# A decoder layer on eight cores: the mixer's products in plain fp32, splits only for the folded q, k and v weights

## The chip, the cores and the metric

The kernel runs on the 8 cores of one Trainium2 chip. Each core computes 2 of the 16 sequences with all the weights; no core talks to another. The metric is the device time of the slowest core in microseconds (us), as the median of several executions. The engines of a core are TensorE (PE: matmul, with the weight load shown apart as PEld), VectorE (DVE), ScalarE (ACT), GpSimd (POOL) and SyncE (SP), whose queue issues all DMAs here.

## What is computed

The reference is one post-norm decoder layer in fp32, with x and ctx of shape (16, 128, 256). The parts that the change and the prediction speak of:

```python
# mixer
qkv = rms(x) @ w_qkv.T;  q, k, v = split(qkv, 3);  q = rms(q);  k = rms(k)
w = exp(k)
y = sigmoid(q) * (cumsum(w * v) / (cumsum(w) + 1e-06))
u, g = split(y @ w_swiglu.T, 2)
x = layernorm(x + (x + u * silu(g) @ w_out.T))
# attention: 16 q and 16 qx heads, 8 k/v heads from x, 8 kx/vx heads from ctx, fp8-rounded inputs
q, k, v, qx = (fp8_roundtrip(ln(x) / in_scale) * in_scale) @ w.T * w_scale   # per kind
kx, vx = split(ctx @ w_kv_x.T, 2);  q, k, qx, kx = per-head layer norms
x = layernorm(x + (x + fp8_linear(concat(attn(q, k, v), attn(qx, kx, vx)))))
# feed-forward with top-2 LoRA experts
x = layernorm(x + (x + ffn(x)))
```

## The kernel before

Everything stays on chip; only weights stream in. They come as chunks of 128 x 1024 fp32 (512 KB; qkv has 768 columns, low 528), in the order of the table `CHUNKS`: qkv 0 and 1, kx 0, vx 0, kx 1, vx 1, ug 0 and 1, out 0, ug 2 and 3, out 1, then k 0, q 0, v 0, k 1, v 1, q 1, q 2, q 3, then proj and q 4 to 7 alternating, the rest of proj and the feed-forward's. SyncE issues them in this order (`load_weights`) into `raw`, a ring of 10 slots; the load of a chunk waits until the chunk 10 places ahead of it has been split, or, if that one is used whole, until its last product has been made.

**Split products.** A float32r matmul reads 4-byte numbers at reduced precision in one pass; a plain fp32 matmul stands in the trace as two records for each product, a float32r one as one. The kernel before uses split products in the mixer, the context projections and the q, k, v projections. A number is written as high + low, both float32r. ScalarE makes the high part (`split_high`, L316; `keep_high` for turned activations, L379; `hidden_high`, L887). The low part is raw minus high: GpSimd makes it for kx 0 and 1, ug 1 to 3, out 0 and 1 (`split_low`, L324); VectorE for qkv, vx, ug 0 and all q, k, v chunks (`split_low_dve`, L332), for turned activations (`keep_low`, L383) and for the hidden values (`hidden_low`, L1123). In the mixer and the context each product is then three matmuls (`three`): high x high, low x high, high x low. The q, k and v chunks are "folded": high and low also take the scales `fold` in, in two pieces of 512 columns. Their other factor `xq` is a rounded fp8 value that needs no low part, so their products are two matmuls (L557); proj and the feed-forward's weights are used whole, in plain fp32 (L604, L767, L803, L811). Split chunks live in a ring of 9 slots.

**Order of the work.** The order on each engine is written out by hand; the engines meet at semaphores.

- Start: ScalarE squares x, GpSimd makes the root (`rms_root`), VectorE xn; TensorE turns xn and ctx (L355) and makes qkv (L645), 2 sequences of 768 columns by 2 chunks. ScalarE's queue: highs of qkv, turned x and ctx, highs of kx 0, vx 0, kx 1, squares of the first sequence's q and k (L855), high of vx 1, squares of the second, then after GpSimd's root (L1016 to L1027) the exponentials (L870).
- TensorE makes three context products (`cross`, L660, of eight; one is 2 chunks by 512 columns), waits for VectorE's `w_wv` (L1108), makes the running sums `cum` with the triangular matrix `upto` (L669, two plain fp32 products of 512 columns), four more context products, the turn of y, and the last. VectorE makes y from the sums (L1112 to L1116).
- The loop over 8 hidden chunks k ("the loop"): TensorE makes ug(k), four products of 256 columns (L686), and then out(k-2), two products of 256 columns (L698). ScalarE: silu(k), high of hid(k-1), one chunk's high. VectorE: hid(k) (L1131), low of hid(k-1), for k < 4 the statistics of one kx item (L443), for 3 <= k < 7 one folded low (k 0, q 0, v 0, k 1). GpSimd, when its lows are done and all kx statistics there, runs `context_norm`: two roots (L463, L464) and, for four kx items, two operations on 128 x 512 (L512, L513); behind it stands the layer norm's root `ln_root` (L416).
- Then the first layer norm (L1139 to L422), the low of v 1 on VectorE, the turn of xn, ScalarE's four scaled copies fy (L908), of which VectorE makes the rounded xq (`steps_of`, first instruction L1148, and `round_off`), the projections, the head norms with their roots on GpSimd (`head_root`, L463 to L475), and 16 attention units n (4 heads of one sequence each): scores (L574), row maximum (L1203), exponentials (L938), turned probabilities, L604's output product three units later. The lows of q 1 and q 2 stand between the head statistics before unit 0, that of q 3 in unit 0, those of q 4 to q 7 in units 1, 3, 5, 7; the highs of q 5 to q 7 in units 0, 2, 4.
- `stay_busy` (L361) is filler on TensorE. Last comes the feed-forward, with the last sum on z at L1363.

## Time and profile before

| | us |
|---|---|
| median of 3 runs (lowest to highest) | 230.05 (229.57 to 232.21) |
| the profiled execution | 230.46 |
| its span, slowest core (core 2) | 228.7 |
| spans of cores 0 to 3 | 228.0, 227.4, 228.7, 226.7 |
| spans of cores 4 to 7 | 227.4, 225.0, 226.0, 228.6 |
| TensorE, VectorE, ScalarE, GpSimd busy | 191.7, 155.6, 125.0, 108.2 |

The profile records one execution. A span goes from a core's first instruction to its last; the rest of the execution's time lies around it. Busy times add the instructions of an engine, and say nothing of what waits for what: for that one reads the chain (followed back from the last instruction, at each step to what released it) and the timelines, in which a bracket gives the idle time ahead of an instruction and who ended it. Unless another core is named, all rows are core 2's. A matmul's record is longer than its share of the array, since matmuls are pipelined; the distance from one start to the next is what it costs.

### The profile page before, as it was taken

Reading aid. Unit: us, or ns where it says so; the run is one execution under the profiler, and the core shown is the slowest. Engines: PE = TensorE matmul, PEld = TensorE weight load, DVE = VectorE, ACT = ScalarE, POOL = GpSimd, SP = SyncE. Lnnn points to the kernel's source line nnn. Section 1 sums busy time; section 2 is a strip of 40 time slices with the busy share of each in tenths; the row PEclk is TensorE's granted clock in tenths of the full one; section 3 lists DMA queues with packets and bytes.
Section 4 is the critical chain, followed back from the end, with each engine's and each line's share of the span. In section 5 each row is a group of like instructions: output and inputs, shape, how many; then the busy total and the mean of one; then the engine's idle time right before and its main releaser. Section 6 shows DMA issues by size and latency. Waiting matters only on the chain.

```text
span 228.7 us, 3366 instructions; the slowest of 8 cores (225.0 to 228.7 us)
## 1 busy us (share of the span) xinstructions
PE 191.7 (84%) x1073; PEld 163.0 (71%) x1073; DVE 155.6 (68%) x360; ACT 125.0 (55%) x328; POOL 108.2 (47%) x125
## 2 busy tenths in 40 slices
PE   0596899794978985988989899999987989899990
PEld 0484488794966775777979798888876877677770
DVE  0672495999489799789999996866459447322154
ACT  4566578688493849995947475756440034131200
POOL 3064466599707675647575757485440100212121
PEclk9999699998599998899999999999999999999997
DMA  6999925966020220200414031502000000000001
GB/s 167 285 317 355 337 81 156 332 213 196 29 92 0 92 71 25 92 1 3 130 55 128 14 128 56 187 1 92 0 4 0 0 0 3 0 0 0 0 3 46
DMA packets 6208, 21.09 MB, mean 92 GB/s; under 512 B 688, under 2 KB 816, under 8 KB 6192
## 3 DMA queue, kind: packets, MB, share of 16 engines
q1 hardware_dynamic: 6192, 20.89, 28.5%
q8 instruction: 9, 0.15, 0.3%
q14 instruction: 7, 0.06, 0.1%
HBM read 20.62 MB, written 0.26 MB: 91 GB/s over the span
## 4 chain that ended last, share of the span: by engine, by line
PE 26%; POOL 23%; issue 19%; DVE 13%; ACT 10%; DMA 5%; SPq 2%; POOLq 0%; DVEq 0%; ACTq 0%
POOL fsum L1054 7%; POOL head_rstd L464 7%; DMA raw<-in_vx 5%; POOL probs L1048 4%; PE region L767 4%; PE p_last L604 2%; PE region L698 2%; PE region L803 2%; DVE hidt_low L1123 2%; PE region L660 2%; PE region L686 2%; ACT probs L938 2%; PE turn L355 2%; PE cum L361 2%; DVE split_low L332 2%
## 5 line engine op out<-in xcount | busy, mean ns | idle before, releaser
L604 PE MATMUL p_last<-raw,catq 128*128 128x256 f32 x128 | 31.2, 386 | 4.6 <-DVE catq L1226 4.6
L1048 POOL TENSOR_TENSOR probs<-probs,precip 128x512 f32<-128x512 f32 x16 | 17.2, 1078 | 31.8 <-DVE precip L1207 31.8
L604 PEld LDWEIGHTS p_last<-raw,catq 128*128 128x128 f32 x128 | 23.1, 190 | 9.3 <-DVE catq L1226 6.8
L938 ACT ACTIVATE probs<-cum,negmax 128x128 f32<-128x128 f32 x64 | 22.6, 374 | 5.8 <-DVE negmax L1203 5.0
L324 POOL TENSOR_TENSOR split_low<-raw,split_high 128x1024 fp32r<-128x1024 f32 x7 | 17.8, 2552 | 16.4 <-ACT split_high L316 16.4
L332 DVE SCALAR_TENSOR_TENSOR split_low<-raw,fold,split_high 128x512 fp32r<-128x512 f32 x24 | 24.3, 1049 | 0.0
L945 ACT ACTIVATE pt<-turn 128x512 f32<-128x512 f32 x16 | 9.7, 604 | 24.7 <-PE turn L355 24.6
L1071 POOL TENSOR_TENSOR part<-act,weight 128x256 f32<-128x256 f32 x8 | 6.0, 754 | 29.7 <-ACT act L989 18.7
L557 PE MATMUL region<-split_high,xq 128*128 128x512 f32 x38 | 16.9, 444 | 2.8 <-DVE xq L1176 2.8
L1203 DVE TENSOR_REDUCE negmax<-cum 128x4 f32<-128x512 f32 x16 | 11.0, 687 | 11.9 <-PE cum L574 11.9
L464 POOL TENSOR_TENSOR head_rstd<-head_rstd,half_neg 128x8 f32<-128x8 f32 x10 | 17.1, 1711 | 0.8
L1054 POOL TENSOR_TENSOR fsum<-fy,fstep 128x512 f32<-128x512 bf16 x14 | 17.5, 1247 | 0.0
L316 ACT ACTIVATE split_high<-raw,fold 128x512 fp32r<-128x512 f32 x24 | 16.0, 729 | 0.0
L557 PE MATMUL region<-split_low,xq 128*128 128x512 f32 x38 | 15.5, 407 | 0.0
L316 ACT ACTIVATE split_high<-raw 128x1024 fp32r<-128x1024 f32 (+1 forms) x12 | 12.2, 1026 | 4.3 <-DMA raw<-in_qkv 1.8
L983 ACT ACTIVATE act<-region,vec 128x256 f32<-128x256 f32 x8 | 3.8, 474 | 18.4 <-PE region L803 17.3
L938 ACT ACTIVATION_READ_ACCUMULATOR probs<-cum,negmax 128x1 f32 x64 | 13.7, 214 | 0.0
L361 PE MATMUL cum<-ident 128*128 128x128 f32 x101 | 13.6, 284 | 0.0
L489 DVE TENSOR_SCALAR qn<-region,head_stats,head_rstd 128x128 f32<-128x128 f32 x36 | 12.3, 404 | 1.7 <-POOL head_shift L475 1.5
L1340 DVE TENSOR_TENSOR mixed<-act,cum 128x256 f32<-128x256 f32 x8 | 3.4, 421 | 14.8 <-PE cum L811 14.2
L443 DVE BATCH_NORM_STATS2 head_stats<-region 128x6 f32<-128x256 f32 x34 | 12.6, 416 | 0.8 <-PE region L557 0.8
L532 ACT ACTIVATE qt<-turn,vec 128x512 f32<-128x512 f32 x16 | 12.8, 801 | 0.0
(222 smaller groups left out, 538.7 us busy)
## 6 DMA issues: line engine op xcount, KB each, us to landing
raw<-in_q SPq DMA_DIRECT2D x8, 512.0 KB, 6.0
raw<-in_proj SPq DMA_DIRECT2D x8, 512.0 KB, 3.8
raw<-in_ug SPq DMA_DIRECT2D x4, 512.0 KB, 14.5
raw<-in_w SPq DMA_DIRECT2D x4, 512.0 KB, 4.1
raw<-in_kx SPq DMA_DIRECT2D x2, 512.0 KB, 9.1
raw<-in_vx SPq DMA_DIRECT2D x2, 512.0 KB, 10.7
raw<-in_out SPq DMA_DIRECT2D x2, 512.0 KB, 15.9
raw<-in_k SPq DMA_DIRECT2D x2, 512.0 KB, 12.9
```

Source lines behind the costliest of these rows:

```text
L316: last = act.activation(split[0][:, s % SPLIT_RING, cols], raw[:, n % RAW_RING, cols], ACT.Identity, scale=scale)
L324: pool.tensor_tensor(split[1][:, s % SPLIT_RING, cols], raw[:, n % RAW_RING, cols], split[0][:, s % SPLIT_RING, cols].bitcast(F32), ALU.su ...
L332: last = dve.scalar_tensor_tensor(split[1][:, s % SPLIT_RING, cols], raw[:, n % RAW_RING, cols], scale, split[0][:, s % SPLIT_RING, cols]. ...
L361: pe.transpose(cum[:, 0, 0:P], ident[:], ident[:])
L443: last = dve.bn_stats(stats[:, h:h + 2, :].rearrange("p h s -> p (h s)"), heads[:, h:h + 2, :].rearrange("p h d -> p d h"))
L464: return pool.tensor_tensor(rstd, rstd, half_neg[:], ALU.pow)
L532: act.activation(to, bank_of((kind, c, t)).rearrange("p (h t) -> p h t", h=UNIT), ACT.Identity, bias=lnv[:, 2 * ln + 1:2 * ln + 2], scale= ...
L557: mm = pe.matmul(bank_of_item(kind, c, t), left, right, start=k == 0, stop=k == len(parts) - 1)
L604: mm = pe.matmul(p_out[:, t, :], catq[:, n % 4, h, :], whole_weights("proj", a, slice(h * D, (h + 1) * D)), start=n == 0 and h == 0, stop= ...
L938: last = act.activation(probs[:, n % 2, h, :], p_score[:, h, :], ACT.Exp, bias=negmax[:, n % 2, h:h + 1], accum_out=psums[:, n % 2, h:h + 1])
L1048: pool.tensor_tensor(probs[:, n % 2], probs[:, n % 2], precip[:, n % 2, :].unsqueeze(2).to_broadcast([P, UNIT, P]), ALU.mult).then_inc(p_n ...
L1054: pool.tensor_tensor(csum[:, n % 2], cy[:, n % 2], cstep[:, n % 2], ALU.add).then_inc(cat_sum, 1)
```

## The change

1. All mixer and context products are plain fp32: `three`, `pair`, `keep_high`, `keep_low`, `hidden_high`, `hidden_low` and GpSimd's `split_low` go. The turned x, ctx and y are copied once by ScalarE (`keep_turned`), and out(k) reads `hid` itself.
2. Only the 12 folded q, k, v chunks are split. ScalarE makes the highs, VectorE all the lows (`split_low`, now the old `split_low_dve`).
3. `raw` gets 13 slots instead of 10, the split ring 7 instead of 9. The load of a chunk waits until an unfolded one 13 places ahead has been used, or a folded one split.
4. In the loop hid(k) waits for out(k-2) (`mix_out`), where before the high of hid(k) did. The highs of k 0 to q 2 now stand in steps 1 to 7 of the loop, the lows of k 0, q 0, v 0, k 1, v 1, q 1 in steps 2 to 7.
5. Behind the loop: the low of v 1 leaves the place ahead of fy; q 2's low stands where q 1's stood, and q 2's old place is empty. ScalarE's high of q 3 stands in q 4's old place, and q 4 to q 7's in units 0, 2, 4, 6.

```diff
-RAW_RING = 10
-SPLIT_RING = 9
+RAW_RING = 13
+SPLIT_RING = 7
...
-WHOLE = ("proj", "low", "w1", "b1", "a2", "w2")
-SPLIT = [c for c in CHUNKS if c[0] not in WHOLE]
+SPLIT = [c for c in CHUNKS if c[0] in FOLDED]
...
-                if before[0] in WHOLE:
+                if before[0] in FOLDED:
+                    wait_split(sp, before)
+                else:
                     wait_used(sp, *before)
-                else:
...
-        def split_low_dve(dve, *chunks):
+        def split_low(dve, *chunks):
...
-                last.then_inc(low_by_dve, 1)
+                last.then_inc(low_done, 1)
...
-        def keep_high(act, entry, to):
+        def keep_turned(act, entry, to):
             wait_turned(act, entry)
-            act.activation(to[0][:].rearrange("p c t -> p (c t)"), bank_of(entry), ACT.Copy).then_inc(kept, 1)
-
-        def keep_low(dve, entry, to):
-            dve.wait_ge(kept, SPLIT_TURNS.index(entry) + 1)
-            dve.tensor_tensor(to[1][:].rearrange("p c t -> p (c t)"), bank_of(entry),
-                              to[0][:].rearrange("p c t -> p (c t)").bitcast(F32), ALU.subtract).then_inc(freed(entry), 1)
...
-        high_at = {0: [("q", 5)], 2: [("q", 6)], 4: [("q", 7)]}
+        high_at = {0: [("q", 4)], 2: [("q", 5)], 4: [("q", 6)], 6: [("q", 7)]}
         low_at = {1: [("q", 4)], 3: [("q", 5)], 5: [("q", 6)], 7: [("q", 7)]}
...
-                            x = [p[:, c, t * P:(t + 1) * P] for p in xnt]
-                            for q, (left, right) in enumerate(three(x, weights("qkv", c, slice(lo, hi)))):
-                                mm = pe.matmul(p_qkv[:, t, lo:hi], left, right, start=c == 0 and q == 0,
-                                               stop=c == DC - 1 and q == 2, skip_group_check=True)
+                            mm = pe.matmul(p_qkv[:, t, lo:hi], xnt[:, c, t * P:(t + 1) * P], whole_weights("qkv", c, slice(lo, hi)),
+                                           start=c == 0, stop=c == DC - 1, skip_group_check=True)
...
-                                for q, (w, x) in enumerate(three(weights("ug", k // 2, slice(at, at + P)), [s[:, c, :] for s in yt])):
-                                    mm = pe.matmul(p_gu[k % 2][:, m * T:(m + 1) * T], w, x, start=c == 0 and q == 0,
-                                                   stop=c == DC - 1 and q == 2, skip_group_check=True)
+                                mm = pe.matmul(p_gu[k % 2][:, m * T:(m + 1) * T], whole_weights("ug", k // 2, slice(at, at + P)), yt[:, c, :],
+                                               start=c == 0, stop=c == DC - 1, skip_group_check=True)
...
-                        pe.wait_ge(hid_low, o + 1)
+                        pe.wait_ge(hid_done, o + 1)
                         for t in range(SEQS):
-                            for q, (x, w) in enumerate(three([s[:, o % 2, t * P:(t + 1) * P] for s in hidt],
-                                                             weights("out", o // 4, slice((o % 4) * D, (o % 4 + 1) * D)))):
-                                mm = pe.matmul(p_mix[:, t, :], x, w, start=o == 0 and q == 0 and t == 0,
-                                               stop=o == FC - 1 and q == 2 and t == 1, skip_group_check=True)
+                            mm = pe.matmul(p_mix[:, t, :], hid[:, o % 2, t * P:(t + 1) * P],
+                                           whole_weights("out", o // 4, slice((o % 4) * D, (o % 4 + 1) * D)),
+                                           start=o == 0 and t == 0, stop=o == FC - 1 and t == 1, skip_group_check=True)
...
-                split_high(act, ("qkv", 0), ("qkv", 1))
-                keep_high(act, ("x",), xnt)
-                keep_high(act, ("ctx",), ctxt)
-                split_high(act, ("kx", 0), ("vx", 0), ("kx", 1))
+                keep_turned(act, ("x",), xnt)
+                keep_turned(act, ("ctx",), ctxt)
...
-                    if t == 0:
-                        split_high(act, ("vx", 1))
...
+                for item in CROSS[BEFORE_SUMS:-1]:
+                    keep_cross(*item)
+                keep_turned(act, ("y",), yt)
+                keep_cross(*CROSS[-1])
+
+                act.wait_ge(vec_step, VEC_STEPS)
+                for k in range(FC):
+                    act.wait_ge(gu_done, 2 * (k + 1))
+                    wait(act, hid_done, k - 1)
...
+                    act.activation(silu[:, k % 2, :], p_gu[k % 2][:, 0:T], ACT.Silu).then_inc(silu_done, 1)
                     if k >= 1:
-                        hidden_high(k - 1)
-                    if k == 2:
-                        act.wait_ge(vec_step, VEC_STEPS)
-                    split_high(act, *CHUNKS[NUMBER["ug", 3] + k:NUMBER["ug", 3] + k + 1])
-                split_high(act, ("q", 3))
+                        split_high(act, SPLIT[k - 1])
...
-                split_high(act, ("q", 4))
+                split_high(act, ("q", 3))
...
-                split_low(pool, ("ug", 1), ("out", 0), ("ug", 2), ("ug", 3), ("out", 1))
                 context_norm(pool)
                 ln_root(pool, 0)
...
+                for k in range(FC):
+                    dve.wait_ge(gu_done, 2 * k + 2)
+                    dve.wait_ge(silu_done, k + 1)
+                    wait(dve, mix_out, k - 1)
+                    dve.tensor_tensor(hid[:, k % 2, :], p_gu[k % 2][:, T:2 * T], silu[:, k % 2, :], ALU.mult).then_inc(hid_done, 1)
                     if k < 2 * SEQS:
                         context_statistics(dve, *divmod(k, SEQS))
-                    if 3 <= k < 7:
-                        split_low_dve(dve, CHUNKS[NUMBER["k", 0] + k - 3])
+                    if k >= 2:
+                        split_low(dve, SPLIT[k - 2])
...
-                split_low_dve(dve, ("v", 1))
...
-                split_low_dve(dve, ("q", 1))
+                split_low(dve, ("q", 2))
                 head_apply_first(dve, "k", 0)
                 head_apply_first(dve, "q", 0)
                 steps_of(3)
                 for t in range(SEQS):
                     head_statistics(dve, "k", 1, t)
-                split_low_dve(dve, ("q", 2))
```

Two places show how instructions move. The first is on VectorE, from the last hid of the loop to the first operation on fy. hid, resid, xn are the mixer's hidden values, its result with the residual, and the normalised result; the kernel before:

```order
L1131 TENSOR_TENSOR hid<-region,silu 128x256
L1123 TENSOR_TENSOR hidt_low<-hid,hidt_high 128x256 x2
L1139 SCALAR_TENSOR_TENSOR resid<-resid,region 128x512
L403 BN_STATS ln_stats<-resid 128x6 x2
L406 BN_AGGR ln_mv<-ln_stats 128x2 x2
L409 TENSOR_SCALAR ln_den<-ln_mv 128x2
L410 TENSOR_SCALAR ln_den<-ln_mv 128x2
L422 TENSOR_SCALAR xn<-resid,ln_mv,ln_rstd 128x256 x2
L422 TENSOR_SCALAR resid<-resid,ln_mv,ln_rstd 128x256 x2
L332 SCALAR_TENSOR_TENSOR split_low<-raw,fold,split_high 128x512 x2
L1148 TENSOR_SCALAR fy<-fy 128x512
```

and the changed kernel, same place:

```order
L1061 TENSOR_TENSOR hid<-region,silu 128x256
L308 SCALAR_TENSOR_TENSOR split_low<-raw,fold,split_high 128x512 x2
L1067 SCALAR_TENSOR_TENSOR resid<-resid,region 128x512
L372 BN_STATS ln_stats<-resid 128x6 x2
L375 BN_AGGR ln_mv<-ln_stats 128x2 x2
L378 TENSOR_SCALAR ln_den<-ln_mv 128x2
L379 TENSOR_SCALAR ln_den<-ln_mv 128x2
L391 TENSOR_SCALAR xn<-resid,ln_mv,ln_rstd 128x256 x2
L391 TENSOR_SCALAR resid<-resid,ln_mv,ln_rstd 128x256 x2
L1075 TENSOR_SCALAR fy<-fy 128x512
```

The two lows of the hidden values are gone, the low of q 1 (row 2) now stands ahead of the residual, and the low of v 1 ahead of fy is gone.

The second is on GpSimd, from the second mixer root to context_norm. ss_qk are the sums of squares of q and k, kx_rstd the roots of the context heads; the kernel before:

```order
L324 TENSOR_TENSOR split_low<-raw,split_high 128x1024 x2
L1016 TENSOR_SCALAR ss_qk<-ss_qk 128x4
L1017 TENSOR_TENSOR ss_qk<-ss_qk,half_neg 128x4
L1027 TENSOR_SCALAR ss_qk<-ss_qk 128x2
L324 TENSOR_TENSOR split_low<-raw,split_high 128x1024 x5
L463 TENSOR_SCALAR kx_rstd<-kx_stats 128x8
L464 TENSOR_TENSOR kx_rstd<-kx_rstd,half_neg 128x8
```

and the changed kernel:

```order
L962 TENSOR_SCALAR ss_qk<-ss_qk 128x4
L963 TENSOR_TENSOR ss_qk<-ss_qk,half_neg 128x4
L972 TENSOR_SCALAR ss_qk<-ss_qk 128x2
L432 TENSOR_SCALAR kx_rstd<-kx_stats 128x8
L433 TENSOR_TENSOR kx_rstd<-kx_rstd,half_neg 128x8
```

All seven lows on GpSimd are gone, two ahead of the root and five ahead of context_norm.

## Rows read from the trace of the kernel before

**Rows 1.** The page's first line.
```profile
span 228.7 us, 3366 instructions; the slowest of 8 cores (225.0 to 228.7 us)
```

**Rows 2.** The chain that ended last, core 2: start us, us, what.
```profile
5.05 12.41 DMA raw<-in_vx
...
23.83 3.42 PE cum L669 x4
...
31.74 1.40 PE p_last L660 x6
...
48.19 0.71 PE region L698 x6
...
216.09 0.86 PE cum L811 x4
```

**Rows 3.** Timeline of ScalarE, core 2: start us, us, engine, line, what.
```profile
18.45 0.36 ACT L855 ACTIVATE squares<-region 128x256 f32<-128x256 f32 x1
```

**Rows 4.** TensorE, core 2: the loop's start, the wait before out(6).
```profile
35.04 0.39 PE L686 MATMUL region<-xnt_high,split_high 128*128 128x256 f32 x1
...
56.26 0.55 PE L698 MATMUL region<-split_high,hidt_high 128*128 128x256 f32 x1 [3.08 <-DVE hidt_low L1123]
```

**Rows 5.** VectorE of core 2, then of core 5, and core 5's GpSimd.
```profile
65.58 0.29 DVE L1148 TENSOR_SCALAR fy<-fy 128x512 bf16<-128x512 bf16 x1 [0.53 <-ACT fy L908]
...
222.66 0.69 DVE L1363 TENSOR_TENSOR z<-cum,z 128x512 f32<-128x512 f32 x1 [1.35 <-PE cum L837]
...
61.96 0.28 DVE L1148 TENSOR_SCALAR fy<-fy 128x512 bf16<-128x512 bf16 x1
...
219.04 0.69 DVE L1363 TENSOR_TENSOR z<-cum,z 128x512 f32<-128x512 f32 x1 [1.35 <-PE cum L837]
...
58.30 1.01 POOL L416 TENSOR_TENSOR ln_rstd<-ln_den,half_neg 128x4 f32<-128x4 f32 x1 [0.22 <-DVE ln_den L410]
```

**Rows 6.** TensorE in qkv: two rows of core 2, one of core 3.
```profile
10.09 0.78 PE L645 MATMUL region<-split_high,xnt_high 128*128 128x512 f32 x1
...
14.22 0.28 PE L645 MATMUL region<-split_high,xnt_low 128*128 128x256 f32 x1
...
15.42 0.34 PE L645 MATMUL region<-split_high,xnt_low 128*128 128x256 f32 x1
```

**Rows 7.** Stretches of core 2; third from the end the granted clock.
```profile
21.00:24.00 3.00, 1.03 (x5) 0.54 (x4) 1.01 (x2) 2.69 (x7) 0.23 (x1) 0.81 1.01 356
25.00:26.00 1.00, 1.00 (x2) 0.33 (x1) 0.00 (x0) 0.74 (x1) 0.17 (x1) 0.50 1.09 344
...
100.00:150.00 50.00, 47.89 (x286) 42.37 (x286) 44.32 (x103) 32.89 (x113) 30.55 (x34) 1.00 0.24 80
```

**Rows 8.** VectorE in the loop: two folded lows, and statistics.
```profile
49.43 1.40 DVE L332 SCALAR_TENSOR_TENSOR split_low<-raw,fold,split_high 128x512 fp32r<-128x512 f32 x2
...
51.95 2.98 DVE L332 SCALAR_TENSOR_TENSOR split_low<-raw,fold,split_high 128x512 fp32r<-128x512 f32 x2
...
L443 DVE BATCH_NORM_STATS2 kx_stats<-kt_cross 128x6 f32<-128x256 f32 x8 | 3.0, 420 | 0.0
```

**Rows 9.** GpSimd, core 2: context_norm's first and last, and the root.
```profile
45.62 0.63 POOL L463 TENSOR_SCALAR kx_rstd<-kx_stats 128x8 f32<-128x8 f32 x1 [2.40 <-DVE kx_stats L443]
...
50.70 1.05 POOL L512 TENSOR_TENSOR kt_cross<-kt_cross,kx_stats 128x512 f32<-128x512 f32 x1
...
59.27 1.04 POOL L513 TENSOR_TENSOR kt_cross<-kt_cross,kx_rstd 128x512 f32<-128x512 f32 x1
61.30 1.01 POOL L416 TENSOR_TENSOR ln_rstd<-ln_den,half_neg 128x4 f32<-128x4 f32 x1 [0.98 <-DVE ln_den L410]
```

**Rows 10.** Timeline of GpSimd, core 2: roots of q 0 and of k 1.
```profile
76.20 1.67 POOL L464 TENSOR_TENSOR head_rstd<-head_rstd,half_neg 128x8 f32<-128x8 f32 x1
...
82.85 2.04 POOL L464 TENSOR_TENSOR head_rstd<-head_rstd,half_neg 128x8 f32<-128x8 f32 x1
```

**Rows 11.** ScalarE's longest waits from 84 to 172 us.
```profile
ACT pt L945 <- PE turn L355: 24.6, 13, 2.6
```

89 lines of the change are left out of this document (17 added, 72 removed).

## The prediction

> **What bounds the kernel now.** I read the page first, then the chain of waits up to the first layer norm, then the timeline of each engine in that stretch, last the same marks on other cores. The slowest core spans 228.7 us [rows 1]. Up to 65 us the chain changes hands: the DMA of vx 1 and ScalarE's splits up to 18.45, then GpSimd's root and ScalarE's exponentials, then TensorE from 23.83 to 35.0 almost without a break [rows 2, 3]. In the loop over the eight hidden chunks, which starts at 35.04, TensorE waits for VectorE instead, longest 3.08 us before out(6), for hidt_low [rows 4]. After that the layer norm's root stands behind context_norm on GpSimd.
>
> What counts downstream is one mark, the first VectorE instruction on fy. On core 2 it starts at 65.58 and the last sum on z at 222.66; on core 5 at 61.96 and 219.04 [rows 5]. Both distances are 157.08 us, though core 2 lost clock in between: what the change does up to this mark reaches the end one for one. The profiled execution took 230.46 us, 1.76 more than its span, and 0.41 more than the median of the runs.
>
> **TensorE: three cheap passes become one dear product.** Three split products of 512 columns take 0.70 us at full clock (six in 1.40). A plain fp32 product of 256 columns takes 0.43 (two in 0.86), so one of 512 takes 0.86; at half clock 1.71, as the two cum products show with 3.42 [rows 2]. The mixer has 22 product pieces' worth of 512 columns in qkv and the context (6 and 16) and 48 of 256 in ug and out. Six split products of 256 take 0.71, so a triple 0.36. The change adds 22 x 0.16 + 48 x 0.07 = 6.9 us of TensorE at full clock. It removes 12 whole-chunk highs on ScalarE, 7 whole-chunk lows on GpSimd, 5 unfolded lows, three turned lows and eight hidt_low on VectorE. The sum below says how much of either lies on the path.
>
> **Up to the loop, core 2.** The first qkv product starts at 10.09 behind the turns of ctx, which stay. The array runs at half rate (1.2 of 2.4 GHz) until 14.1, though no granted clock under 1.00 is recorded there, and at full after; the engine has worked without a rest since the turns [rows 6]. qkv is 6 x 0.86 = 5.15 us at full rate; 4.05 us at half do 2.0 of it, so it ends at 17.2, 1.0 later than now. But ScalarE no longer waits for vx 1: its squares of the second half start at 17.35, not 18.45. From these to the cum products it took 5.38 (18.45 to 23.83) [rows 2, 3], so cum starts at 22.7. TensorE's three context products need 3 x 1.71 until 22.35 and just cover that wait; now it rests there, and the granted clock is 0.50 at 25 us [rows 7]. Without the rest I take cum at full rate, 1.7 instead of 3.42: it ends at 24.4, not 27.25. Then come four context products (6.85), the turn of y (0.44) and the last product (1.71), and the loop starts at 33.4; y stays hidden: the chain already passes through these products and not through y [rows 2], and they grow. The granted 0.81 of 21 to 24 us [rows 7] I keep for as long as now: some 3 us of TensorE work on the path at 0.81 is 0.6. Loop start 34.0, now 35.04.
>
> **The loop.** Per chunk TensorE needs 6 x 0.43 = 2.6 us. ScalarE has silu and a folded high, about 1.7, hidden. VectorE has hid and, for the first four chunks, two statistics, some 0.42 each on 256 columns and 0.75 for a pair, and from the third chunk a folded low of 1.40, or 2.98 where GpSimd works on 128x512 tiles at the same time [rows 8]. hid(k) now waits for out(k-2); behind it on VectorE stand the statistics and lows, and GpSimd waits for the statistics. The fourth statistics end 10 x 0.86 + 0.2 for the handover + 0.4 + 0.75 = 9.9 after the start. context_norm then takes 14.7 us (45.62 to 60.31) [rows 9]; beside it run five contended halves of lows where now run two and three smaller hidt_low: I add 0.8. GpSimd reaches the root at 34.0 + 9.9 + 15.5 = 59.4. VectorE's own queue gets to ln_den at 34.0 + 25.2 (low of v 1 until 19.9, hid(7) 20.3, low of q 1 until 23.2, residual and statistics 1.95), so both engines are late together and TensorE's eighth out, at 20.7 + a little, is not the bound. The root is now at 61.30 [rows 9]. From root to mark core 5 takes 3.66 [rows 5]; with half clock core 2 takes 4.28. Before the turn of xn TensorE rests some 3 us, so I allow 0.3 for a fall of the clock. Mark: 59.4 + 3.7 + 0.3 = 63.4, core 2 now 65.6.
>
> **The slowest core.** Without the old falls of the clock the start decides. Core 3's array goes to full rate only at 15.42 [rows 6]: half of 1.3 us later, with its later ctx 0.8. Slowest mark 64.2 against core 2's 65.6: -1.4.
>
> **Behind the mark.** The low of v 1 between layer norm and fy has cover now (VectorE idles 0.53 behind it): nothing. q 2's low takes q 1's place, and the one before round_off(3) goes. The root of k 1 beside it took 2.04 where the uncontended one took 1.67 [rows 10]; that root feeds q 1's. I take 0.7, these 0.4 and nearly as much for the small instruction ahead of it, between 0 and the 1.4 of the low itself. ScalarE's highs shift: q 3 now waits for k 0's projections, but the next thing ScalarE does, a turn of kx, is handed over by TensorE only after these; q 7's comes at unit 6, where ScalarE waits 24.6 us in 13 turns for TensorE [rows 11]. Nothing. Lows at units 1, 3, 5, 7 stay.
>
> **Queues.** SP issues three chunks earlier and then waits for use instead of a split. q 1 waits for kx 1, used by 30 us, and is needed in the loop's seventh step at 50; q 2 for vx 1, used by 34, needed at 53. Even vx 1 in the fullest stretch took 12.41 us from issue to landing [rows 2]: hidden.
>
> **Sum.** -1.4 - 0.7 = -2.1: span 226.6, execution 228.4, median 228.0. Unknown: contention of GpSimd and VectorE, from 1.0 less (the uncontended 1.04 per norm step [rows 9]) to 2.0 more; clock, from 0.9 less (nothing lost) to 5 more; behind the mark from 0.7 less to 0.7 more. A measurement here tells about 1% (2.3 us) from no change.
>
> One rule speaks against this sum on the port. Rows show a folded low stretched from 1.40 to 2.98 us beside GpSimd's steps [rows 8], 1.6 lost, while the eight steps took 9.6 (50.70 to 60.31) with 1.04 for an undisturbed one [rows 9], 1 us lost for all their neighbours: the two overlap in part. The Trainium skill (SBUF — State Buffer, Who interferes with whom) says that a VectorE instruction with two SBUF inputs contends with GpSimd's reads, and for the pair of ports that the loser blocks fully; the trace agrees that it contends, not fully that it blocks.
>
> **Rivals.**
> 1. Forecast, 228.0 (226.4 to 229.8), 0.45.
> 2. The clock stays at full throughout and GpSimd is stretched no more than now: -0.9 - 0.8 - 0.7 = 225.6. For it: TensorE's rests in the mixer go. Against: 0.81 stood after a busy stretch, not after a rest. 0.20.
> 3. Slower: the granted 0.81 that stands at 21 to 24 us on core 2 does not end there, as TensorE no longer rests, and holds through the mixer. 10.7 us up to the loop become 13.2 (1.9 more than I count), the 8.6 us up to the statistics become 10.6, and turn, fillers and the first projections add 1.1: 233.0. It decides from about 2 us of lateness at the loop's start. Against: from 100 to 150 us the granted clock is 1.00 with TensorE busy 47.9 of 50 us [rows 7]. 0.12. The Trainium skill (TensorE: Matmul & The Clock Gate, Seeing it yourself) has a limiter that takes a whole die to 13/16 and holds it while the load lasts; 0.81 is that figure, but the later stretch doesn't show it holding.
> 4. Every low in the loop takes 3.0, not only those beside context_norm. VectorE's chunk is then 3.4, above TensorE's 2.6, and the root comes 3.7 later: 231.7. Against: lows beside GpSimd's roots took 1.40. 0.08.
> 5. Port time adds in full: roots 5.1, eight steps at 1.1 with their gaps and five halves of 0.70 make 17.4, not 15.5: 230.0. The page's rule above would make it so. 0.08.
> 6. The half clock comes back on some core during the context products or at the loop's end, as now: +2.0, 230.0. 0.07.
>
> **Numbers.** Faster by over 1% (under 227.75): nearly half of case 1 (0.21) and all of case 2 (0.20), 0.41. Slower by over 1%: case 3, 0.12, and a little of 4: 0.13. Within: 0.46. The range leaves out part of 2 and of 3: 225.2 to 232.0.
>
> **What would show it.** Right: no granted 0.50 between 22 and 28 us on any core; cum products 0.86 apart each; the loop starting 1 us earlier on core 2; no wait of TensorE for VectorE in the loop above 0.5; GpSimd reaching the root without a wait; 157.1 minus 0.7 behind the mark. Wrong: 0.81 beyond 26 us, lows of 3 us before context_norm, or a root that waits for ln_den by a microsecond.

## The result, and the profile after

The changed kernel takes 228.38 us, the median of 14 runs (227.92 to 229.30); the kernel before took 230.83 in the same comparison (14 runs, 229.57 to 232.21). The ratio is 0.9895, with a 95% interval of 0.9872 to 0.9917: about 1% faster, 2.45 us. The forecast was 228.0.

The first lines of the page, and its row of the granted clock in 40 slices, against [rows 1]:

```profile
span 226.7 us, 3164 instructions; the slowest of 8 cores (225.1 to 226.7 us)
...
PE 193.6 (85%) x1001; PEld 156.0 (69%) x1001; DVE 139.9 (62%) x344; ACT 112.3 (50%) x308; POOL 90.6 (40%) x118
...
PEclk9999999999979999999999999999999999999998
```

The span is 2.0 us shorter, with 202 instructions fewer. One slice of the clock is low, the twelfth (from about 62 to 68 us); nothing is low at 21 to 28 us, where [rows 7] had 0.81 and 0.50. The stretches of core 6, the slowest, say the same; the columns are those of [rows 7]:

```profile
21.00:24.00 3.00, 2.88 (x7) 1.06 (x6) 1.02 (x2) 1.87 (x5) 0.00 (x0) 1.00 0.86 309
...
25.00:26.00 1.00, 1.00 (x4) 0.52 (x3) 0.97 (x2) 0.00 (x0) 0.00 (x0) 1.00 1.10 381
...
28.00:58.00 30.00, 29.21 (x136) 23.13 (x135) 19.51 (x33) 17.08 (x30) 12.83 (x11) 1.00 0.53 179
...
62.00:64.00 2.00, 2.00 (x10) 2.00 (x11) 0.41 (x2) 1.02 (x3) 0.00 (x0) 0.50 1.14 272
```

TensorE is busy for 2.88 of the 3 us in which core 2 of the kernel before was busy for 1.03. The chain that ended last on core 6, from the cum products into the loop, answers to [rows 2]:

```profile
22.73 1.96 PE cum L635 x4
...
33.71 1.74 PE region L651 x8
35.52 1.28 ACT L843
37.87 1.97 PE region L651 x8
```

The cum products take 1.96 where they took 3.42. And ScalarE stands in the chain between two pieces of TensorE's loop. ScalarE's and TensorE's own timelines show with what; the first row of ScalarE answers to [rows 3], the first of TensorE to [rows 4]:

```profile
17.50 0.38 ACT L817 ACTIVATE squares<-region 128x256 f32<-128x256 f32 x1 [1.60 <-PE region L612]
...
35.52 1.28 ACT L843 ACT_TABLE_LOAD   x1 [1.17 <-PE region L651]
36.81 0.77 ACT L843 ACTIVATE silu<-region 128x256 f32<-128x256 f32 x2
```
```profile
33.55 3.62 PE L651 MATMUL region<-xnt,raw 128*128 128x256 f32 x16
37.87 1.97 PE L651 MATMUL region<-xnt,raw 128*128 128x256 f32 x8 [0.71 <-DVE hid L1061]
...
57.28 1.25 PE L337 MATMUL cum<-ident 128*128 128x128 f32 x10
61.82 1.12 PE L331 MATMUL turn<-ident,xn 128*128 128x128 f32 x4 [3.29 <-DVE xn L391]
```

The table load (ACT_TABLE_LOAD, which stands ahead of the first silu) is not new. The chain of the kernel before passes through it as well, on core 2:

```profile
35.00 0.60 ACT v_cross L864
35.61 1.19 ACT L893
```

There it follows ScalarE's last copy at once, 0.57 us after the loop's start at 35.04 [rows 4], beside TensorE's first chunk. In the changed kernel it starts 1.97 us after the loop's start, when TensorE has handed over. So the first silu comes 3.26 or 3.27 us after the loop's start on all eight cores, where it came after 1.87 to 1.89. The one wait that is new in ScalarE's queue between that copy and the load is the one for `vec_step`, which stood in step 2 of the loop before; that it is this wait which holds the load back is likely, but no run tests it alone.

TensorE's rows have two idle spans: 0.71 us in the loop's second chunk, behind the table load, and 3.29 us ahead of the turn of xn, after which the turn of four takes 1.12. The waits for hidt_low [rows 4] are gone. Core 6's GpSimd answers to [rows 9 and 10]:

```profile
44.60 0.63 POOL L432 TENSOR_SCALAR kx_rstd<-kx_stats 128x8 f32<-128x8 f32 x1 [24.42 <-DVE kx_stats L412]
...
49.62 1.05 POOL L481 TENSOR_TENSOR kt_cross<-kt_cross,kx_stats 128x512 f32<-128x512 f32 x1
50.75 1.37 POOL L482 TENSOR_TENSOR kt_cross<-kt_cross,kx_rstd 128x512 f32<-128x512 f32 x1
52.07 1.49 POOL L481 TENSOR_TENSOR kt_cross<-kt_cross,kx_stats 128x512 f32<-128x512 f32 x1
...
58.99 1.04 POOL L482 TENSOR_TENSOR kt_cross<-kt_cross,kx_rstd 128x512 f32<-128x512 f32 x1
59.99 1.01 POOL L385 TENSOR_TENSOR ln_rstd<-ln_den,half_neg 128x4 f32<-128x4 f32 x1
...
81.29 1.67 POOL L433 TENSOR_TENSOR head_rstd<-head_rstd,half_neg 128x8 f32<-128x8 f32 x1
```

The root has no wait ahead of it: GpSimd alone sets it. In the kernel before it waited for VectorE's ln_den on all eight cores, from 0.22 us (core 5, [rows 5]) to 0.98 (core 2, [rows 9]). Its neighbours on VectorE, and the mark and the last sum on z, against [rows 8 and 5]:

```profile
46.36 1.41 DVE L308 SCALAR_TENSOR_TENSOR split_low<-raw,fold,split_high 128x512 fp32r<-128x512 f32 x2
...
51.53 2.58 DVE L308 SCALAR_TENSOR_TENSOR split_low<-raw,fold,split_high 128x512 fp32r<-128x512 f32 x2
...
64.03 0.29 DVE L1075 TENSOR_SCALAR fy<-fy 128x512 bf16<-128x512 bf16 x1 [1.62 <-ACT fy L854]
...
220.73 0.69 DVE L1289 TENSOR_TENSOR z<-cum,z 128x512 f32<-128x512 f32 x1 [1.35 <-PE cum L801]
```

From mark to z it is 156.70 us, where it was 157.08.

Where the time came from shows best with the same four starts read on every core: the first cum product, the layer norm's root, the mark, the last sum on z. The kernel before has to be read in three lines, as its cores differ:

| starts, us | cum | cum to root | root to mark | mark | mark to z |
|---|---|---|---|---|---|
| before, cores 0, 1, 2, 7 (half clock in cum) | 23.78 to 24.45 | 36.72 to 37.55 | 3.67 to 4.37 | 64.39 to 65.61 | 157.04 to 157.08 |
| before, cores 3, 4 (in between) | 23.96, 24.87 | 35.50, 35.07 | 4.20, 4.43 | 63.66, 64.37 | 157.11, 157.10 |
| before, cores 5, 6 (full clock in cum) | 23.34, 23.48 | 34.96, 35.03 | 3.66, 4.46 | 61.96, 62.97 | 157.08, 157.06 |
| after, all eight | 21.12 to 22.73 | 37.25 to 37.26 | 3.72 to 4.04 | 62.41 to 64.03 | 156.64 to 156.70 |

Three things are in it. The median start of cum went from 23.89 to 21.95, 1.9 us earlier: the splits that stood ahead of it are gone. From cum to the root an undisturbed core went from 35.0 to 37.25, 2.25 us more: 1.4 ahead of the loop's start (9.4 to 10.8 behind cum), the dearer products, and 0.9 behind it (25.5 to 26.4), the table load. And the lost clock, 1.7 to 2.5 us on four of the eight cores, is lost no more. The first two nearly cancel. The core that never fell (core 5, mark 61.96, then 62.41) gained nothing from the change, and the slowest mark, which sets the time, came 1.6 us earlier. Which core is slowest differs from one execution to the next: core 6 is the second to start cum in the kernel before, and the last in the changed kernel and in experiment 2.

In many executions of the experiments the cores of one die or of both stood at a mean granted clock of about 0.87, so below only cores with a mean over 0.94 are read, and times are given only from executions without such cores.

### The profile page after: what moved, and what is told of

Read it like the earlier page. It is cut to its first block, busy times and chain, and to the rows that moved or that the text cites. A ratio compares the mean times of both kernels' runs of the same rounds, so it can differ in the third digit from the quotient of the medians.

```text
span 226.7 us, 3164 instructions; the slowest of 8 cores (225.1 to 226.7 us)
## 1 busy us (share of the span) xinstructions
PE 193.6 (85%) x1001; PEld 156.0 (69%) x1001; DVE 139.9 (62%) x344; ACT 112.3 (50%) x308; POOL 90.6 (40%) x118
## 4 chain that ended last, share of the span: by engine, by line
PE 30%; POOL 29%; issue 18%; DVE 10%; ACT 7%; DMA 3%; SPq 1%; POOLq 0%; DVEq 0%; ACTq 0%
POOL fsum L998 7%; POOL head_rstd L433 7%; POOL probs L992 4%; PE region L731 4%; DMA ctx_in<-in_ctx 3%; PE p_last L625 3%; PE region L612 3%; PE p_last L573 2%; PE region L651 2%; PE region L767 2%; PE region L625 2%; POOL kt_cross L482 2%; POOL kt_cross L481 2%; PE turn L331 2%; ACT probs L884 2%
## 5 line engine op out<-in xcount | busy, mean ns | idle before, releaser
L308 DVE SCALAR_TENSOR_TENSOR split_low<-raw,fold,split_high 128x512 fp32r<-128x512 f32 x24 | 26.0, 1122 | 0.0
L884 ACT ACTIVATE probs<-cum,negmax 128x128 f32<-128x128 f32 x64 | 22.7, 375 | 5.2 <-DVE negmax L1129 3.7
L526 PE MATMUL region<-split_high,xq 128*128 128x512 f32 x38 | 16.3, 429 | 1.1 <-DVE xq L1103 1.1
L651 PE MATMUL region<-xnt,raw 128*128 128x256 f32 x64 | 15.0, 380 | 0.7 <-DVE hid L1061 0.7
L526 PE MATMUL region<-split_low,xq 128*128 128x512 f32 x38 | 15.0, 394 | 0.0
L651 PEld LDWEIGHTS region<-xnt,raw 128*128 128x128 f32 x64 | 12.1, 190 | 3.1 <-issue 1.6
L337 PEld LDWEIGHTS cum<-ident 128*128 128x128 f32 x101 | 12.3, 148 | 0.5
## 6 DMA issues: line engine op xcount, KB each, us to landing
raw<-in_k SPq DMA_DIRECT2D x2, 512.0 KB, 15.5
```

Of the source, the lines that this page charges most:

```text
L308: last = dve.scalar_tensor_tensor(split[1][:, s % SPLIT_RING, cols], raw[:, n % RAW_RING, cols], scale, split[0][:, s % SPLIT_RING, cols]. ...
L337: pe.transpose(cum[:, 0, 0:P], ident[:], ident[:])
L526: mm = pe.matmul(bank_of_item(kind, c, t), left, right, start=k == 0, stop=k == len(parts) - 1)
L651: mm = pe.matmul(p_gu[k % 2][:, m * T:(m + 1) * T], whole_weights("ug", k // 2, slice(at, at + P)), yt[:, c, :], start=c == 0, stop=c == D ...
L884: last = act.activation(probs[:, n % 2, h, :], p_score[:, h, :], ACT.Exp, bias=negmax[:, n % 2, h:h + 1], accum_out=psums[:, n % 2, h:h + 1])
```

## The experiments

**1. Fillers in the kernel before.** Is it the clock that was won? Ahead of the cum products of the kernel before:

```
                 pe.wait_ge(cross_kept, 2)
+                stay_busy(pe, 20)
                 for t in range(SEQS):
                     pe.wait_ge(weighed, 1)
```

> The kernel before, with 20 filler transposes on TensorE between the third context product and the two cum products; nothing else. Clock theory: what the change won up to the mark (first VectorE instruction on fy) is the granted clock that TensorE lost in its rest at 21 to 24 us, not the removed splits. Then no granted 0.50 at 25 to 28 us, cum products 0.86 apart instead of 1.71, and the cores that lost clock there (0, 1, 2 and 7, marks 64.4 to 65.6) come to where the undisturbed ones stood (core 5: 61.96): slowest mark 62.5 to 64.0, slowest span 225.8 to 227.2, ratio 0.985 to 0.994. Rival (the removed split work is what was won): the cum products get faster but the loop starts no earlier than 34.5, slowest mark 65 or more, ratio 1.00. Second rival: the fillers run over and delay cum, ratio above 1.00.

Neither place of the theory was hit: cum started at 25.28 to 27.37 and the marks stood at 64.53 to 66.81. Two executions took 231.68 and 232.27 us, beside 229.74 and 230.89 of the kernel before. TensorE of core 3:

```profile
23.04 2.40 PE L361 MATMUL cum<-ident 128*128 128x128 f32 x20 [1.56 <-ACT kt_cross L865]
25.28 1.88 PE L670 MATMUL cum<-w_wv,upto 128*128 128x512 f32 x4
```

The second rival happened: the fillers waited for ScalarE's copies and then stood in front of cum. On core 3 cum took 1.88. But the half clock did not stay away everywhere: on cores 0, 4 and 6 the granted clock was 0.50 from 25 to 27 us, and on 4 and 6 cum, which started at 27.37 and 27.11, still took 2.11 and 2.26. There the fillers themselves had begun only after a rest (2.23 us on core 4). The next run moves them.

**2. The same, in an unread bank and ahead of the wait.**

```
+                for _ in range(18):
+                    pe.transpose(turn[:, 0, 0:P], ident[:], ident[:])
                 pe.wait_ge(cross_kept, 2)
```

> The kernel before with 18 filler transposes right behind the third context product, ahead of every wait, into a bank of turn that nobody reads then. The earlier fillers stood behind a wait for ScalarE's copies: TensorE rested 1.56 us, then they ran 2.40 us and cum began at 25.28 on core 3 instead of 23.96. Clock theory: these begin at 21.5 and end by 23.7, cum begins as before (23.3 to 24.9) and takes 1.9 us for the pair on every core, no granted 0.50 from 24 to 28 us, slowest mark 62.5 to 64.4 (65.61 before): span 226.5, ratio 0.990, no worse than the changed kernel. Rival: the clock was a by-product, and the marks stay above 65.

Cum now starts where it did (23.16 to 25.15, median 23.80), takes 1.96 at most on all eight cores, and the granted clock is 1.00 from 15 to 30 us on all. From cum to root it is 34.99 to 35.72, where the undisturbed cores had 34.96 and 35.03. The up to 0.7 us between them are lost at the loop's end: every core has a granted 0.50 for 3 to 7 us between 53 and 61 us, around the wait for hidt_low or behind it, and the root waits 0.25 to 0.99 us for VectorE. The slowest mark is 64.53 (65.61 before), on core 6 with the latest cum. Two executions took 228.98 and 229.25 us beside 229.66, 230.55 and 230.55 of the kernel before: the means are 1.1 us apart, nearly half of what the whole change brings, with not one product changed. From two and three executions that is a rough size; the slowest marks are 1.1 apart too. The theory holds for the 0.50; but the changed kernel's 228.38 is lower, so "no worse than the changed kernel" was too much: mark to z stays at 157.07 to 157.25, and the slowest start of cum stays late.

**3. Half of the change: qkv and context in fp32, loop as before** (and rings of 12 and 8 slots). The first run of it:

```
-                            for q, (left, right) in enumerate(three(x, weights("qkv", c, slice(lo, hi)))):
-                                mm = pe.matmul(p_qkv[:, t, lo:hi], left, right, ...
+                            mm = pe.matmul(p_qkv[:, t, lo:hi], xnt[:, c, t * P:(t + 1) * P], whole_weights("qkv", c, slice(lo, hi)), ...
...
-                split_high(act, ("kx", 0), ("vx", 0), ("kx", 1))
...
-                split_low(pool, ("kx", 0), ("kx", 1))
```

> The kernel before with only qkv and the context products in plain fp32; ug and out stay split as before. Theory: the early half of the change carries the gain on the path up to the loop, and the loop half is worth nothing (from loop start to mark it took 30.5 us before and 30.4 after). So loop starts at 33.0 to 33.8 on the slowest core with no granted 0.50 at 25 us, mark 63.7 to 64.3, and 157.1 behind the mark as in the kernel before: span 227.2, time 228.8, ratio 0.992. Rival: the fp32 loop is what helps (no wait for hidt_low): this kernel stays at 1.00 or above.

All eight cores had a mean granted clock of 0.86 (loop starts 34.08 to 35.64), so it says nothing of the question. It was run once more:

> The same kernel as early_fp32 (qkv and context in fp32, ug and out split), again, because its profile had a granted 0.81 on all cores from 24 us on. Theory: at full clock the loop starts at 33 to 33.8 on the slowest core, from loop start to mark 30.0 to 30.6, slowest mark 63.7 to 64.3, ratio 0.992: all of the gain comes from ahead of the loop. Rival: the fp32 loop helps by itself, this stays at 1.00 or above.

Six cores are read. Their cum starts at 21.47 to 23.32 and takes 1.96 at most, their loop starts at 32.20 to 34.05, 10.73 behind cum; cum to root takes 37.22 to 37.33, the same as with the whole change (37.25), and mark to z 157.06 to 157.33. The slowest mark among them is 64.21. The spans of the six are 226.3 to 227.5 (before 225.0 to 228.7); there is no time to compare. So the earlier start and the kept clock come with the fp32 qkv and context.

The equal 37.2, however, comes about another way. Core 0, TensorE and its stretch from 56 to 57 us, then GpSimd:

```profile
54.39 0.36 PE L699 MATMUL region<-split_high,hidt_high 128*128 128x256 f32 x1 [3.09 <-DVE hidt_low L1113]
...
56.00:57.00 1.00, 1.00 (x7) 1.00 (x7) 0.00 (x0) 0.00 (x0) 1.00 (x2) 0.50 0.20 78
```
```profile
59.34 1.01 POOL L420 TENSOR_TENSOR ln_rstd<-ln_den,half_neg 128x4 f32<-128x4 f32 x1 [0.89 <-DVE ln_den L414]
```

On all six cores context_norm is done 36.33 to 36.35 us behind cum, and the root then waits 0.89 to 0.99 for VectorE, which waits for the last two outs; TensorE makes them late, after its wait for hidt_low, and at half clock. With the whole change VectorE is ready 36.27 behind cum and GpSimd is the late one, because of the table load. With the table load out of the way (experiment 4) the whole change has 36.31. So on these cores the fp32 loop, without hidt_low, is worth 0.9 us up to the root, and the displaced table load took 0.9 away again; the "worth nothing" of the expectation is a balance of two. Most of the 0.9 is clock: on core 5 of the kernel before, whose outs ran at full clock behind the same wait (3.07), the root waited only 0.22.

**4. The table ahead of the loop.** In the changed kernel:

```
                 keep_cross(*CROSS[-1])
+                act.activation(scratch[:], half_neg[:, 0:1], ACT.Silu)
```

> The changed kernel, with one tiny Silu on ScalarE ahead of the loop, so that the table is loaded while TensorE still works. Theory: the table load of 1.28 us that begins only after TensorE's first handover delays silu(0) and hid(0), TensorE waits 0.71 us for hid before ug(1), and all that follows, context_norm and the root, is later by that: now the wait goes, mark 0.6 to 0.8 earlier on every core, span 226.0, time 227.7 (0.7 below the changed kernel's 228.38). Rival: GpSimd's 15.4 us start from the fourth statistics, which wait for VectorE and not for silu: below 0.2 us.

On the four cores that are read cum to root fell from 37.25 to 36.31, by 0.94, more than expected. From root to mark it is 3.58 on three of them and 4.02 on the fourth, where it was 3.72 to 4.04. ScalarE, core 2, then TensorE, core 2:

```profile
34.63 1.28 ACT L838 ACT_TABLE_LOAD   x1
35.92 0.20 ACT L838 ACTIVATE scratch<-half_neg 128x1 f32<-128x1 f32 x1
36.03 0.36 ACT L844 ACTIVATE silu<-region 128x256 f32<-128x256 f32 x1
```
```profile
33.81 5.34 PE L651 MATMUL region<-xnt,raw 128*128 128x256 f32 x24
38.99 1.03 PE L661 MATMUL region<-raw,hid 128*128 128x256 f32 x4
...
61.15 0.66 PE L331 MATMUL turn<-ident,xn 128*128 128x128 f32 x4 [3.29 <-DVE xn L391]
```

Three chunks of ug run in one piece now, with no wait for hid. The load of 1.28 us no longer waits for TensorE's first handover. The Trainium skill (ScalarE: Activation LUTs, What ACT_TABLE_LOAD costs) describes it as an instruction of ScalarE itself; it says 1283 ns, and the trace agrees with 1.28.

**5. The root ahead of the last context item.** In GpSimd's order:

```
                     heads, wider = context_heads(c, t), ...
+                    if (c, t) == (1, 1):
+                        ln_root(pool, 0)
...
                 context_norm(pool)
-                ln_root(pool, 0)
```

> The changed kernel with GpSimd's root of the layer norm moved ahead of the last context item (two steps of 1.04 to 1.5 us). Theory: GpSimd sets the root: it was reached at 59.99 on core 6 while VectorE's ln_den was ready at 59.00. Now GpSimd waits for VectorE, root at about 59.1, mark 0.9 to 1.0 earlier on every core, span 225.8, time 227.5. Rival (VectorE and GpSimd are late together, so whoever is relieved wins nothing): below 0.3 us. Second rival: the last context item, now 2 us later, makes the turn of kx 1 or the first sum on fy late and gives it back: mark earlier, but over 157 us behind it.

Half right. Two cores are read. Cum to root fell from 37.25 to 36.30, as expected (0.95), but root to mark rose from 4.04 to 5.55, and the mark was 0.55 later. VectorE of core 3, and GpSimd beside it:

```profile
57.98 2.24 DVE L391 TENSOR_SCALAR xn<-resid,ln_mv,ln_rstd 128x256 f32<-128x256 f32 x2 [1.12 <-POOL ln_rstd L385]
```
```profile
57.91 1.04 POOL L483 TENSOR_TENSOR kt_cross<-kt_cross,kx_stats 128x512 f32<-128x512 f32 x1
59.04 1.04 POOL L484 TENSOR_TENSOR kt_cross<-kt_cross,kx_rstd 128x512 f32<-128x512 f32 x1
```

The pair that makes xn takes 0.73 elsewhere. Neither rival had named this place.

**6. The same, with the item held back** until both products of the layer norm are done:

```
                         ln_root(pool, 0)
+                        pool.wait_ge(ln_done, 2)
```

> The changed kernel with the root ahead of the last context item, as in root_early, and that item now held until both products of the layer norm are done on VectorE (ln_done at 2). In root_early the root stood 0.97 us earlier, but the pair of products that makes xn took 2.24 us instead of 0.73, beside GpSimd's step of 1.04. Theory: contention alone gave it back: xn takes 0.73 again, from cum start to mark 40.3 us instead of 41.3, on every core with a full clock: time 227.4. Rival: another cost of the early root remains, 41 us or more.

On six cores cum to root is 36.29 to 36.30 and root to mark 3.58: 39.87 together, where it was 41.29 and in the last run 41.84. The pair for xn takes 0.73 again, so contention alone had given the 1.5 back; a further 0.46 is the turn of xn, which takes 0.66 instead of 1.12 after a rest of 2.33 us, and that the expected 40.3 did not count. But mark to z is 157.39 to 158.20 instead of 156.68. The item now ends inside VectorE's first steps on fy; core 0, VectorE and GpSimd:

```profile
62.32 0.29 DVE L1077 TENSOR_SCALAR fy<-fy 128x512 bf16<-128x512 bf16 x1 [1.16 <-ACT fy L857]
62.65 1.01 DVE L1080 TENSOR_SCALAR fstep<-fy 128x512 uint16<-128x512 uint16 x1
```
```profile
62.37 1.14 POOL L485 TENSOR_TENSOR kt_cross<-kt_cross,kx_rstd 128x512 f32<-128x512 f32 x1
```

An fstep of 0.29 took 1.01, which is the 0.7 of the better cores. Three of the six (0, 3 and 4) lose 0.8 more; their granted clock from 90 to 95 us is 0.76 to 0.79, that of the others 0.97 or 1.00, as in experiment 8.

**7. The loop's highs and lows one chunk earlier.**

```
-                    if k >= 1:
-                        split_high(act, SPLIT[k - 1])
+                    if k < FC - 1:
+                        split_high(act, SPLIT[k])
...
-                    if k >= 2:
-                        split_low(dve, SPLIT[k - 2])
+                    if 1 <= k < FC - 1:
+                        split_low(dve, SPLIT[k - 1])
```

> The changed kernel with only the loop's highs and lows one chunk earlier (highs from chunk 0, lows from chunk 1), so that two folded lows instead of three run beside context_norm. Contention theory: each stretched low takes 1.2 us more and stretches GpSimd's steps from 1.04 to 1.37 or 1.49; with one low fewer beside them context_norm takes 14.6 us instead of 15.4 and the root and the mark come 0.8 us earlier: from cum start to mark 40.5 instead of 41.3. Rival (the port costs GpSimd nothing that matters): 41.3. Second rival: the low at chunk 1 holds up hid(2), worse than 41.3.

Cum to root fell to 36.48 on all eight cores, by 0.77. Two of GpSimd's stretched steps, one of 1.49 and one of 1.38, are at 1.04 again, which is 0.79. So a folded low beside context_norm costs the path 0.8 us. One execution took 228.09, with cum starting as late as 23.62 on its slowest core (22.73 in the changed kernel's).

**8. A second low behind the mark.** The low of q 2 is computed twice, at its place and ahead of round_off(3):

```
-                split_low(dve, ("q", 2))
+                split_low_again(dve, ("q", 2))
...
+                dve.wait_ge(again, 1)
+                split_low(dve, ("q", 2))
                 round_off(3)
```

> The changed kernel with the low of q 2 computed twice: at its place behind q 0's statistics, and again ahead of round_off(3), where the kernel before had it; so two lows of 1.40 us stand there, as before. From the mark to the last sum on z it took 157.08 us before and 156.70 after. Theory: the removed low is that difference (the root of k 1 ran beside it): 157.1 here. Rival: the difference is from elsewhere (ScalarE's highs, the proj loads), and it stays at 156.7.

On six cores mark to z is 157.07 to 157.25, as expected, and the root of k 1 beside the low is at 2.04 again, as in [rows 10]; core 3:

```profile
80.73 2.04 POOL L441 TENSOR_TENSOR head_rstd<-head_rstd,half_neg 128x8 f32<-128x8 f32 x1
```

Cores 5 and 7 need 0.8 more (158.06 and 157.93). On core 5 it is lost between the second and the third score, where the granted clock from 90 to 95 us is 0.73, while core 6 has 1.00 there:

```profile
90.00:95.00 5.00, 5.00 (x26) 4.15 (x26) 3.00 (x6) 4.37 (x15) 2.72 (x3) 0.73 0.22 56
```

The ratio to the kernel before is 0.995 (0.993 to 0.997), from two executions.

**9. More fillers ahead of the turn of xn.**

```
-                stay_busy(pe, 10)
+                stay_busy(pe, 34)
                 pe.wait_ge(ln_done, 1)
```

> The changed kernel with 34 instead of 10 filler transposes ahead of the turn of xn. Before that turn TensorE rested 3.29 us on core 6 and the turn of four took 1.12 us at a granted 0.50 instead of 0.66. Theory: the rest makes the fall; without it the turn takes 0.6 to 0.7 and root to mark is 3.6 instead of 4.04 on every core: 0.4 us. In silu_ahead and held_item, with a rest shorter by about a microsecond, it was 3.58 on most cores. Rival: the fillers run over the root and the turn comes later than now.

Root to mark is 3.58 or 3.59 on all eight cores (3.72 to 4.04 without), as expected; core 7:

```profile
57.48 3.88 PE L337 MATMUL cum<-ident 128*128 128x128 f32 x34
62.02 0.66 PE L331 MATMUL turn<-ident,xn 128*128 128x128 f32 x4 [0.67 <-DVE xn L391]
```

The turn takes 0.66 after a rest of 0.67 us. From 53 to 68 us the granted clock is 1.00 on all eight cores, where without these fillers it falls to 0.50 on all eight. The rest does not fix the turn's time, though. After the same 3.29 us it took 0.80 to 1.12 on the changed kernel's cores, 0.66 to 1.12 in experiment 8, and 0.65 or 0.66 on three cores of experiment 4, whose rest was not shorter as the expectation has it (that of experiment 6 was, 2.33). Where the fall comes only behind the turn, it costs the mark nothing. One execution took 228.16, inside the changed kernel's 227.92 to 229.30: the gain rests on the rows.

**10. Together.** Experiments 4, 6 and 7 in one kernel:

> The changed kernel with three things: the Silu table loaded ahead of the loop (1.3 us from cum to mark in its run), the root ahead of the held last context item (1.0 expected), and the loop's highs and lows one chunk earlier, so that the last low is done one chunk before the end and VectorE reaches the layer norm's statistics about 1.4 to 2.6 us earlier. Theory: from cum start to mark 41.3 becomes 37.9 if both engines get there early (root at L0 + 23), 39.0 if the lows earlier only shift the contention onto the fourth statistics: time 225.0 to 226.1. Rival: lows at chunk 1 make hid(2) and hid(3) and the fourth statistics late, TensorE waits for hid, and nothing beyond 1.3 is left.

On six cores cum to mark is 37.74 or 37.75, and mark to z 157.40 to 157.48; there is no time to compare. The better end of the expectation came. The two held steps still cost 0.7 behind the mark, so only the last of them stays behind the root in the next:

```
                     pool_chain(pool, pool.tensor_tensor(heads, heads, wider(kx_stats[:, c, t, :, 1]), ALU.subtract))
+                    if (c, t) == (1, 1):
+                        ln_root(pool, 0)
+                        pool.wait_ge(ln_done, 2)
                     pool.tensor_tensor(heads, heads, wider(kx_rstd[:, c, t]), ALU.mult).then_inc(kx_normed, 1)
```

> As best1 (Silu table ahead of the loop, highs and lows one chunk earlier), but only the second step of the last context item stands behind the root and is held until VectorE has done the layer norm. In best1 GpSimd stood idle 0.71 us before the root, and its two held steps reached into VectorE's first fstep, which took 1.01 us instead of 0.29, so mark to last sum was 157.40 instead of 156.70. Theory: root 0.4 later than in best1 (from cum start to mark 38.2 instead of 37.75), behind the mark 156.7 again: net 0.3 earlier than best1, 3.1 earlier than the changed kernel, time 225.3. Rival: the held step still reaches fy and the total is that of best1.

On the four cores that are read the root is 0.54 later than in the last, the mark 38.28 to 38.30 behind cum, z 156.64 to 156.72 behind the mark. GpSimd of core 0:

```profile
55.24 1.05 POOL L481 TENSOR_TENSOR kt_cross<-kt_cross,kx_stats 128x512 f32<-128x512 f32 x1
56.53 1.01 POOL L385 TENSOR_TENSOR ln_rstd<-ln_den,half_neg 128x4 f32<-128x4 f32 x1 [0.24 <-DVE ln_den L379]
59.03 1.04 POOL L485 TENSOR_TENSOR kt_cross<-kt_cross,kx_rstd 128x512 f32<-128x512 f32 x1 [1.50 <-DVE resid L391]
```

Two executions took 225.74 and 225.80 us, five of the kernel before 230.55 to 231.01: ratio 0.978 (0.976 to 0.981). The expected 225.3 was missed by half a microsecond. This version beats both kernels: it is 2.6 us under the changed one.

## Why the prediction held, point by point

The time came 0.4 us above the forecast and inside the likeliest case. The main step, cum at full clock, and the place where the path ends, GpSimd's root, came as told. That the sum is so close is luck in part. Against the slowest core of the forecast, cum started 0.8 us earlier, the way from there to the loop took 0.5 less, the loop 1.0 more, and the way behind the mark 0.3 more: four errors that nearly cancel (span 226.7, foretold 226.6).

- **TensorE's products: right; the start of cum: 0.8 too late.** The forecast has 22.7 for core 2 and 0.8 more, 23.5, for the slowest, core 3. Core 2 started at 21.90, core 3 at 21.36, and the slowest, core 6, at 22.73; that this equals 22.7 is chance. The step that missed is "the turns of ctx, which stay": on core 2 they stood at 9.32 before and at 8.74 after, as ctx landed earlier in that execution, and qkv took 6.8 us instead of 7.1. The squares of the second half start at 16.67 on core 2 (17.35 foretold) and at 17.50 on core 6. The 0.8 from core 2 to the slowest was right in size, but on another core. TensorE, core 2, changed kernel:

```profile
8.74 1.11 PE L331 MATMUL turn<-ident,ctx_in 128*128 128x128 f32 x4 [0.89 <-DMA ctx_in<-in_ctx]
9.65 6.98 PE L612 MATMUL region<-raw,xnt 128*128 128x512 f32 x16
...
21.90 1.95 PE L635 MATMUL cum<-w_wv,upto 128*128 128x512 f32 x4
```

- **Cum at full clock: right,** 1.96 instead of 3.42. Fillers alone take the 0.50 away in the kernel before (experiment 2), so the cause is TensorE's rest and not the kind of product.
- **The granted 0.81 kept "for as long as now": wrong by 0.6.** It came on no core. The loop starts 10.8 behind cum, where 10.7 was worked out and 11.3 forecast. Why 0.81 appeared on cores 0 to 3 before stays open: in experiment 1 core 2 still rested at 21 to 24 us (busy 0.93 of 3) and had 1.00 there, and neither experiment 1 nor 2 has 0.81 at 19 to 24 us on any core, though their products up to there are those of the kernel before. So neither the rest nor the kind of product is the cause of it by itself, and no run was made for it. Rival 3, that it would hold through the mixer, did not come about in the runs that are compared.
- **The loop, from its start to the root: 25.4 foretold, 26.4 measured.** The step that failed is "ScalarE has silu and a folded high, about 1.7, hidden": its first silu has a table load of 1.28 before it. The kernel before had the load too, beside TensorE's first chunk; now it starts only at TensorE's handover. Experiment 4 takes 0.94 out by moving it, nearly the whole error. TensorE's wait of 0.71 for hid, above the 0.5 that the prediction allowed, comes from it too: in experiment 4 it is gone.
- **Contention: right in kind and size.** Context_norm takes 15.4 (15.5 foretold, with 0.8 for contention, and 17.4 in rival 5); experiment 7 takes back 0.77 with one low fewer. Rivals 4 and 5 fall: lows before context_norm take 1.40, lows beside it 2.27 to 2.64.
- **Both engines late together: only nearly.** VectorE got to the end of ln_den 25.5 us after the loop's start (25.2 foretold), 1.0 ahead of GpSimd. Experiments 5 and 6 show that this one microsecond can be had up to the mark; the last kernel of experiment 10 keeps it behind the mark too.
- **Root to mark: 4.0 foretold, 4.04 measured on the slowest core.** The clock falls at the turn of xn on all eight cores, and experiment 9 shows that filling TensorE's rest keeps it. That is what came of rival 6, at 0.4 instead of 2.0.
- **Behind the mark: 0.7 foretold, 0.4 measured.** The term "and nearly as much for the small instruction ahead of it" was too large: that instruction takes 0.62 as before, only the root went from 2.04 to 1.67. Experiment 8 puts the low back and finds the 0.4 again on six cores.
- **What the root waited for before: misread.** The prediction has the root "behind context_norm on GpSimd". In the kernel before it waited for VectorE on every core, 0.98 us on core 2 [rows 9], behind the outs that TensorE made late and at half clock after its wait for hidt_low. The removed hidt_low is listed among what goes, but its share was never priced; experiments 3 and 4 together show 0.9 us up to the root where the clock falls there, and core 5 before had 0.22.

On the port, rows first: beside GpSimd's steps of 128x512, the pair for xn took 2.24 instead of 0.73 and an fstep 1.01 instead of 0.29, while a folded low of two SBUF inputs took 2.27 to 2.64 instead of 1.40 and stretched the steps to 1.37 to 1.49 in turn. The Trainium skill (SBUF — State Buffer, Who interferes with whom) sets the two apart: with tensor_scalar, which can use both pairs of ports, the loser is blocked for the whole of the other's instruction; with two SBUF inputs it contends for the reads. By that rule xn waits for a step of 1.04, and the trace agrees: in experiment 5 the pair ends at 60.22, right behind GpSimd's second step (59.04 to 60.08), and in experiment 6 the fstep ends at 63.66, right behind the step that ends at 63.51.

## What to carry to other kernels

Ask on every core, not only on the slowest, what a rest of TensorE costs in clock: nearly half of this gain was a clock that a few fillers would have kept. When two variants have the same time up to a point, look in each at who arrives there last, before calling their difference worth nothing. Before a loop that begins with another function of ScalarE, look for its table load and whether it waits for the loop's first handover. When GpSimd's elementwise work is moved to free its queue, look at which VectorE instruction it then lies beside: small single-input ones pay most, so use gaps of VectorE that hold one whole step.

## What was not expected of the hardware

- After the same rest of TensorE of 3.29 us the turn of four takes 0.65 us on some cores and up to 1.12, at a granted 0.50, on others; after 2.33 in experiment 6 and 0.67 in experiment 9 it took 0.66 on all cores that were read. With the root and the mark so near, the difference of 0.46 us reaches the mark.
- Relative to its own time a short VectorE instruction with a single input tensor suffers more from GpSimd than a low with two: 0.29 became 1.01 (3.5 times), 1.40 became 2.64 at most, and 2.98 in the kernel before [rows 8] (2.1 times).
- The fall to 0.50 behind the second score, which costs 0.85 us, comes on some cores of a run and not on others with the same program (experiment 8); what decides it stays open.
